# Layer three's rows of a graph kernel: scattered by the expansion and summed from plain loads, with the key scatters spread over two node products and a layer norm

**Trace summary.** How to read it: one execution, slowest core, us unless ns; L and a number is a source line. 1 busy time by engine, 2 the same in 40 slices (tenths; PEclk the granted TensorE clock), 3 DMA queues, 4 the chain that set the end, 5 groups by cost and what they waited for, 6 DMA issues and landing times. The chain is left out here.

```text
span 18902.1 us, 333620 instructions
## 1 busy us (share of the span) xinstructions
PE 11316.2 (60%) x72558; PEld 8597.6 (45%) x72559; DVE 10279.5 (54%) x36111; ACT 4453.3 (24%) x11901; POOL 9045.6 (48%) x10035
## 2 busy tenths in 40 slices
PE   6555555555544666666586666655555665557886
PEld 5333333333333555555475444442223554336776
DVE  9555555555551333333564777773345554777776
ACT  0111111111110222222211342005400112555665
POOL 0555666555562555555674344540263344553332
PEclk9676677666665666666555566765555555557887
DMA  9522222222213222222433698766642777885454
GB/s 378 209 64 64 64 63 64 64 67 61 63 58 64 56 57 57 57 57 57 73 58 36 227 307 283 216 190 215 200 127 69 222 230 222 262 259 178 172 172 140
DMA packets 2144090, 2589.10 MB, mean 137 GB/s; under 512 B 892242, under 2 KB 1761563, under 8 KB 2143939
## 3 DMA queue, kind: packets, MB, share of 16 engines
q1 hardware_dynamic: 1748902, 1741.10, 31.4%
q0 software_dynamic: 353792, 654.90, 11.7%
q10 hardware_dynamic: 41244, 191.56, 2.6%
HBM read 1738.16 MB, written 848.30 MB: 137 GB/s over the span
## 5 line engine op out<-in xcount | busy, mean ns | idle before, releaser
L565 POOL DMA_INDIRECT edges_by_dst<-rec,pos x1568 | 1538.0, 981 | 2027.1 <-DVE rec L500 1577.6
L983 POOL DMA_INDIRECT sc_rows<-src_table,sc_idx x1664 | 1581.7, 951 | 1470.2 <-DVE sc_tp L1081 820.7
L565 POOL DMA_INDIRECT edges_by_cell<-rec,pos x1568 | 1549.2, 988 | 528.9 <-issue 527.4
L1719 PE MATMUL ex_rows<-table,ex_oh 128*128 x6528 | 1177.8, 349 | 830.4 <-DVE ex_oh L1687 406.7
L1805 PE MATMUL gs_part<-gs_rows,gs_oh 128*128 128x192 bf16 x6528 | 1093.2, 329 | 789.5 <-DVE gs_oh L1778 403.9
L1033 PE MATMUL sc_loc<-dst_table,sc_ohT 128*128 x3328 | 772.2, 405 | 1137.7 <-ACT sc_ohT L999 1090.8
L1767 POOL DMA_INDIRECT gs_rows<-rows_by_src,chunk_read_by_src x1088 | 1072.3, 986 | 759.5 <-PE gs_part L1805 441.2
L2213 PE MATMUL at_part<-cell_edge_term,key_in_block 128*66 128x128 f32 x8704 | 1229.6, 306 | 251.0 <-issue 211.5
L1719 PEld LDWEIGHTS ex_rows<-table,ex_oh 128*128 128x128 bf16 x6528 | 755.2, 132 | 1252.9 <-issue 1213.7
L2213 PEld LDWEIGHTS at_part<-cell_edge_term,key_in_block 128*66 128x66 f32 x8704 | 1143.0, 159 | 326.4 <-issue 314.8
L529 DVE SCALAR_TENSOR_TENSOR junk<-rowb,keycol,earlier 128x128 f32<-128x128 f32 (+1 forms) x3136 | 1150.7, 413 | 199.5 <-issue 195.3
(11 more groups left out here) (394 smaller groups left out, 25919.0 us busy)
## 6 DMA issues: line engine op xcount, KB each, us to landing
ex_keys<-src_key_rows SPq DMA_DIRECT2D x1632, 128.0 KB
rows_by_src<-ex_stage SPq DMA_DIRECT2D x1088, 192.0 KB
rowb<-sort_key_rows SPq DMA_DIRECT2D x392, 512.0 KB
ex_keys<-dst_key_rows SPq DMA_DIRECT2D x1088, 128.0 KB
dst_rows_by_src<-patY ACTq DMA_DIRECT2D x1, 104448.0 KB
gs_rows<-dst_rows_by_src SPq DMA_DIRECT2D x544, 192.0 KB
scored_dst_rows_by_src<-patZ ACTq DMA_DIRECT2D x1, 71808.0 KB
scored_rows_by_src<-ex_stage SPq DMA_DIRECT2D x544, 132.0 KB
```

Of the source, the lines that this page charges most:

```text
L565: nc.gpsimd.indirect_dma_start(out=out, out_offset=bass.IndirectOffsetOnAxis(ap=pos[:, u, k, j:j + 1], axis=0), in_=row, in_offset=None).t ...
L983: nc.gpsimd.indirect_dma_start(out=rows[:, u, j, :], out_offset=None, in_=tabS, in_offset=bass.IndirectOffsetOnAxis(ap=idx[:, u, j:j + 1], ...
L1719: m = nc.tensor.matmul(rows[k][u % 2][r // 2][:, r % 2, 0:W], oh[k][:, u % 2, r * P:(r + 1) * P], t3[:, bass.ds(held[k][u], 1), :].rearran ...
```

**Timings so far.**

| what | us |
|---|---|
| time, median of three runs | 16228.7 (16223.1 to 16231.29) |
| the profiled execution, its span | 18902.1 |
| weighted sum of layer one, with 350 key scatters (profile) | 948 |
| turning of the keys, from the end of that sum to the first step after it (profile) | 10208 to 10280 |
| node product after it, `proj` (profile) | 96 |
| node product of layer two, `lin1` (profile) | 95 |
| expansion of layer two, both lists (profile) | 1175 |
| sum of layer two, both lists (profile) | 989 |
| expansion of layer three, one list (profile) | 680 |
| sum of layer three, one list (profile) | 849 |

**Task.**

```python
# layer two: sums over edges in both directions and the node itself
src_a, dst_a = concat([src, dst, loops]), concat([dst, src, loops])
h = x @ W.T + b
out = segment_sum(h[src_a] * (dinv[src_a] * dinv[dst_a])[:, None], dst_a, N)
...
# layer three: sums over edges in one direction
feat_n = feat * rsqrt(out_deg)[:, None]
h_src = feat_n[src]
copy_sum = segment_sum(h_src, dst, N)
inner_sum = segment_sum(h_src * feat_n[dst], dst, N)
rst = (copy_sum @ weight1 + inner_sum @ weight2) * rsqrt(in_deg)[:, None]
```

**Change tried.** Layer three still expands in the order by source, but the expansion scatters its rows with 544 indirect DMAs to their places in the order by destination, and the sum loads them plainly. For that it needs the inverse places, from the order by source back to the order by destination. So each key scatter carries six numbers in place of four, the two new ones being the chunk's own place in two parts, and `turn_keys` computes the inverse index (`cback`) from them with four vector steps and loads 12 bytes per chunk in place of 8. `turn_keys` moves from the end of the weighted sum to just ahead of the expansion of layer two. The 544 key scatters are spread anew: 56 beside the node tables, 90 beside the softmax, 246 in the weighted sum, 64 beside `proj`, 24 beside the layer norm and 64 beside `lin1`.

```diff
+CARGO = 6
 DUMP = 1024
 BIG = 1.0e30
...
-def layer_norm(nc, counts, D, K, name, out=None):
+def layer_norm(nc, counts, D, K, name, out=None, carrier=None, carried=0):
...
+
+            if carrier is not None:
+                @block.gpsimd
+                def _(pool):
+                    carrier.carry(pool, carried)
...
 CARRIED = 90
+LATER = 64, 24, 64
...
-                left = D.NG - carrier.sent
+                left = D.NG - carrier.sent - sum(LATER)
...
+
+                for part, pattern, first, lane in ((SLOTS, [[0, NG // 2], [P, 2]], 0, 1), (SLOTS + 1, [[1, NG // 2], [0, 2]], -(NG // 4), 0)):
+                    nc.gpsimd.iota(K.cargo[:, :, part].rearrange("p (a b) -> p a b", b=2), pattern=pattern, base=first, channel_multiplier=lane,
+                                   allow_small_or_imprecise_dtypes=True).then_inc(s_dump, 1)
...
-                nc.vector.tensor_copy(K.keyB[:, :, :], raw[:, :, :, 2])
+                nc.vector.tensor_copy(K.cargo[:, :, 0:SLOTS], raw[:, :, :, 2])
...
         pool.nop(nofuse=True)
         for g in range(self.sent, self.sent + count):
             self.nc.gpsimd.indirect_dma_start(out=self.KB, out_offset=bass.IndirectOffsetOnAxis(ap=self.K.cidx[:, g:g + 1], axis=0),
-                                              in_=self.K.keyB[:, g, :], in_offset=None).then_inc(self.s_sc, 16)
+                                              in_=self.K.cargo[:, g, :], in_offset=None).then_inc(self.s_sc, 16)
         self.sent += count
 
 
...
         s_t, s_c, s_kl = sem("tk_turned"), sem("tk_copied"), sem("tk_keys_loaded")
         s_st = [sem(f"tk_stored{u}") for u in range(deep)]
         own = [q for q in chunks if q[0] == 0]
+        shift = 2 * P * (NG // 4)
+        back = ctx.enter_context(nc.sbuf_tensor("tk_back", [P, 2, NG], F32))
+        s_made, s_key, s_back = sem("tk_chunks_numbered"), sem("tk_keys_taken"), sem("tk_back_steps")
         with nc.Block() as block:
+            @block.gpsimd
+            def _(pool):
+                nc.gpsimd.iota(back[:, 1, :], pattern=[[P, NG]], base=D.NCH + 2 * P + 1 - shift, channel_multiplier=1,
+                               allow_small_or_imprecise_dtypes=True).then_inc(s_made, 1)
+
+            @block.vector
+            def _(dve):
+                step = stepper(dve, s_back)
+                dve.wait_ge(s_kl, 16)
+                nc.vector.tensor_copy(K.keyB[:, :, :], K.cargo[:, :, 0:SLOTS]).then_inc(s_key, 1)
+                step(nc.vector.scalar_tensor_tensor(back[:, 0, :], K.cargo[:, :, SLOTS + 1], 2.0 * P, K.cargo[:, :, SLOTS], ALU.mult, ALU.add))
+                dve.wait_ge(s_made, 1)
+                step(nc.vector.scalar_tensor_tensor(back[:, 1, :], K.cargo[:, :, SLOTS], 0.0, back[:, 1, :], ALU.is_lt, ALU.mult))
+                step(nc.vector.scalar_tensor_tensor(back[:, 0, :], back[:, 0, :], float(shift), back[:, 1, :], ALU.add, ALU.add))
+                nc.vector.tensor_copy(K.cback[:, :], back[:, 0, :])
+
             @block.sync
             def _(sp):
                 sp.wait_ge(carrier.s_sc, 16 * NG)
-                sp.dma_start(K.keyB[:, :, :], KB[0:D.NCH, :].rearrange("(g p) c -> p g c", p=P)).then_inc(s_kl, 16)
+                sp.dma_start(K.cargo[:, :, :], KB[0:D.NCH, :].rearrange("(g p) c -> p g c", p=P)).then_inc(s_kl, 16)
                 for q, (k, c, w) in enumerate(chunks):
                     sp.wait_ge(s_c, q + 1)
                     sp.dma_start((K.krA, K.krB)[k][c:c + w, :], rows[0:w, q % deep, :]).then_inc(s_st[q % deep], 16)
             def _(pe):
                 for q, (k, c, w) in enumerate(chunks):
                     if q == len(own):
-                        pe.wait_ge(s_kl, 16)
+                        pe.wait_ge(s_key, 1)
                     wait(pe, s_c, q - deep + 1)
                     nc.tensor.transpose(tps[q % deep][0:w, :], (K.keyA, K.keyB)[k][:, :, :].rearrange("p g r -> p (g r)")[:, c:c + w],
                                         K.identb[:, :]).then_inc(s_t, 1)
...
     return bass.AP(tensor=at.tensor, offset=at.offset + g * (SLOTS * P), ap=[[0, P], [1, SLOTS * P]])
 
 
-def expand_rows(nc, counts, D, K, name, t3, toA, toB):
+def expand_rows(nc, counts, D, K, name, t3, toA, toB, back=False):
 
 
 
         s_oh = {k: counts.get(f"expand_onehots{k}") for k, _, _ in lists}
         s_mm = {k: counts.get(f"expand_products{k}") for k, _, _ in lists}
         s_ev = {k: counts.get(f"expand_evicted{k}") for k, _, _ in lists}
-        s_out = {k: [counts.get(f"expand_stored{k}{u}", k == 0) for u in range(RING)] for k, _, _ in lists}
+        s_out = {k: [counts.get(f"expand_stored{0 if back else k}{u}", back or k == 0) for u in range(RING)] for k, _, _ in lists}
         with nc.Block() as block:
             @block.sync
             def _(sp):
 
                 def store(i, u):
                     g = i * RING + u
-                    if toB is not None:
+                    if not back:
                         wait(sp, s_ev[1], g + 1)
                         sp.dma_start(toB[0:D.NCH, :].rearrange("(g p) c -> p g c", p=P)[:, bass.ds(g, 1), :].rearrange("p o c -> p (o c)"),
                                      stage[1][:, u, :, :].rearrange("p r c -> p (r c)")).then_inc(s_out[1][u].sem, 16)
...
                         pool.nop(nofuse=True)
                         nc.gpsimd.indirect_dma_start(out=toA, out_offset=bass.IndirectOffsetOnAxis(ap=K.cidx[:, g:g + 1], axis=0),
                                                      in_=stage[0][:, u, :, :].rearrange("p r c -> p (r c)"), in_offset=None).then_inc(s_out[0][u].sem, 16)
+                if back:
+                    for g in range(D.NG):
+                        u = g % RING
+                        wait(pool, s_ev[1], g + 1)
+                        pool.nop(nofuse=True)
+                        nc.gpsimd.indirect_dma_start(out=toB, out_offset=bass.IndirectOffsetOnAxis(ap=K.cback[:, g:g + 1], axis=0),
+                                                     in_=stage[1][:, u, :, :].rearrange("p r c -> p (r c)"), in_offset=None).then_inc(s_out[1][u].sem, 16)
 
             @block.vector
             def _(dve):
...
             finished(*[(s, 16 * n) for s in s_key[k]], (s_oh[k], D.NG), (s_mm[k], D.NG), (s_ev[k], D.NG), *[(s, 16 * n) for s in s_out[k]])
 
 
-def sum_rows(nc, counts, D, K, name, acc, fromB, fromA):
+def sum_rows(nc, counts, D, K, name, acc, fromB, fromA, direct=None):
 
 
 
     W = 3 * C
     n = D.NG // RING
-    lists = [q for q in ((0, K.keyA, fromB), (1, K.keyB, fromA)) if q[2] is not None]
+    lists = [q for q in ((0, K.keyA, fromB), (1, K.keyB, fromA), (0, K.keyA, direct)) if q[2] is not None]
+    linear = (0, direct) if direct is not None else (1, fromA)
     with ExitStack() as ctx:
         def sb(nm, s, d):
             return ctx.enter_context(nc.sbuf_tensor(f"{name}_{nm}", s, d))
         oh = {k: sb(f"oh{k}", [P, 2, P, SLOTS], BF16) for k, _, _ in lists}
         rows = {k: sb(f"rows{k}", [P, RING, SLOTS, W], BF16) for k, _, _ in lists}
         part = {k: [ctx.enter_context(nc.psum_tensor(f"{name}_part{k}{u}", [P, 1, W], F32)) for u in range(RING)] for k, _, _ in lists}
-        s_in = {k: [counts.get(f"sum_rows_in{k}{u}", k == 0) for u in range(RING)] for k, _, _ in lists}
+        s_in = {k: [counts.get(f"sum_rows_in{k if direct is None else 1}{u}", k == 0 and direct is None) for u in range(RING)] for k, _, _ in lists}
         s_oh = {k: counts.get(f"sum_onehots{k}") for k, _, _ in lists}
         s_mm = {k: counts.get(f"sum_products{k}") for k, _, _ in lists}
         s_acc = counts.get("sum_added")
         with nc.Block() as block:
             @block.sync
             def _(sp):
-                if fromA is not None:
+                k, of = linear
+                if of is not None:
                     def load(i, u):
                         g = i * RING + u
-                        wait(sp, s_mm[1], g - RING + 1)
-                        sp.dma_start(rows[1][:, u, :, :].rearrange("p r c -> p (r c)"),
-                                     fromA[0:D.NCH, :].rearrange("(g p) c -> p g c", p=P)[:, bass.ds(g, 1), :].rearrange("p o c -> p (o c)")).then_inc(s_in[1][u].sem, 16)
+                        wait(sp, s_mm[k], g - RING + 1)
+                        sp.dma_start(rows[k][:, u, :, :].rearrange("p r c -> p (r c)"),
+                                     of[0:D.NCH, :].rearrange("(g p) c -> p g c", p=P)[:, bass.ds(g, 1), :].rearrange("p o c -> p (o c)")).then_inc(s_in[k][u].sem, 16)
                     skewed(sp, n, [(3, load)])
 
             @block.gpsimd
...
         K.krB = rows_dram("src_key_rows", NG * SLOTS, P, BF16)
         kbD = rows_dram("src_block_rows", NG, P, BF16)
...
         fills = [(YB[0:NCH, :].rearrange("(p n) c -> p n c", p=P), NG, RW)]
         fills32 = [(YB3[0:NCH, :].rearrange("(p n) c -> p n c", p=P), NG, AW)]
         al_scope = ctx
-        K.spare = al_scope.enter_context(nc.sbuf_tensor("first_node", [P, max(NT, 13 * P)], F32))
```

(25 more changed lines are left out.)

**Predicted.** GpSimd's line was taken to bound the weighted sum, DMA engines to be three quarters busy in layer three's expansion, gathers to pace its sum. 130 + 300 - 60 - 10 = 360 us, scaled to 310, gave 15920 us, range 15800 to 16060.

**Outcome.** New time over old: 0.9912, so faster.

The changed kernel took 16078.4 us (median of 4 runs, 16074.09 to 16083.12) against 16225.9 us before on the same chip: ratio 0.9912, 95% interval 0.9899 to 0.9924. It is 148 us faster, where 310 us were forecast.

What follows compares the result with a forecast made beforehand.

Steps and rivals of the forecast that it cites:

- The weighted sum, forecast 130 us less: Weighted sum of layer one: 104 fewer scatters take 146 us off GpSimd's line, counted as 130 us because TensorE becomes the floor.
- The displaced scatters hidden under two node products and a layer norm, 10 us lost in turning the keys: Node products and layer norm hide the moved scatters (64 need 90 us, within a product's 95 us); key turning loses 10 us.
- The sum of layer three, forecast 300 us less: Layer three's sum: plain loads replace gathers, VectorE and TensorE alternate, and 849 us falls to 550 us, 300 us less.
- Scaling the added terms from 360 to 310 us, by 16229/18902: Whole kernel: 360 us gained in the profiled run of 18902 us, scaled to 16228.7 us timed, gives about 310 us.
- The expansion, forecast 60 us more: Layer three's expansion: 544 scatters replace plain stores, needing 661 to 838 us; 740 us taken against 680 us, 60 us lost.
- The strongest way to slower: Layer three's expansion falls to 1175 us, losing 495 us; its sum gains only 250; kernel about 16335 us; slower given 0.04.

**Why the forecast had the direction right and twice the size.**

The change made the kernel 148 us faster (16225.9 to 16078.4 us), where the forecast was 310 us. **The main cause: most of the gain comes from the spread of the key scatters (129 us, 16231.2 to 16102.4 us with layer three put back as it was), while layer three's exchange of gathers for scatters brings only 26 us (16102.4 to 16076.5 us). The sum that loses its gathers was never as long as the forecast took it to be, 707 us and not 849 us, and fell to 609 us and not to 550, so it gained 98 us where 300 were forecast; and the slower expansion took 70 to 87 us of that back.** In the other order, with the spread put back and layer three left changed, layer three brought 49 us (16238.9 to 16189.9 us, interval 29 to 67), which is also far below the forecast. Point by point:

- **The weighted sum, forecast 130 us less: right in size, its reason only in part.** It went from 949 to 827 us, 122 us. The forecast took 146 us of scatters off GpSimd's line and cut that to 130 because TensorE would become the floor. GpSimd's scatters did take 138 us less (490 to 352 us with their idle time), and its additions took 16 us more (452 to 468 us; why is open). TensorE, busy for 743 of the 827 us, came near but was not the floor: GpSimd waited only 24.7 us for the copies that follow TensorE's products, and ScalarE still waited 585.2 us for GpSimd.
- **The displaced scatters hidden under two node products and a layer norm, 10 us lost in turning the keys: right in size, not in place.** From the end of the weighted sum's additions to the first one-hot of layer two's expansion it took 333.4 us against 319.3 us, 14 us more. About 10 of them lie in the layer norm, whose 24 scatters ran 7 us longer than VectorE's own steps, and 3 in the second node product (98.1 against 94.8 us); turning the keys took about as long as before.
- **The sum of layer three, forecast 300 us less: wrong, and the step that failed.** It gained 98 us. The forecast took 849 us as its length and 1.54 us as the pace of a gather. Both were read from one profiled execution that lasted 18902 us where a timed one lasts 16229 us, and that execution was stretched there too. In a second profile of the same kernel (span 16226.5 us) the sum took 707 us and a gather 1.29 us (0.97 us busy and 0.33 us idle ahead of it). So 142 of the 300 us did not exist to be gained. A further 59 us went because the new sum takes 609 us and not 550. The forecast had named the handoffs between TensorE and VectorE and made them too small: TensorE waits 192.4 us for one-hots, VectorE 85.1 and 153.6 us for products.
- **Scaling the added terms from 360 to 310 us, by 16229/18902: wrong.** The stretch was not even. The weighted sum (948 and 949 us) and layer three's expansion (757 and 756 us) were as long in both traces; layer three's sum was 140 us longer in the first. One factor for all shrank terms that were right and left the wrong one far too large.
- **The expansion, forecast 60 us more: about right in size, from a wrong start and partly by luck.** It was read as 680 us from a window that held only 498 of 544 steps; it lasted 756 us before, and takes 826, 827 and 843 us in three traces with the scatters, 70 to 87 us more. So the forecast end of 740 us was missed by about 100 us. The forecast had put 740 between 661 us (GpSimd's issuing alone) and 838 us (1.54 us a scatter, with waits for a free buffer). That 838 lies near the measured time is luck, as the 1.54 us was the pace of a gather in the stretched trace. The waits for buffers were real: the evictions waited 304.6 and 315.8 us for scatters to land. With eight buffers in place of four between the evictions and the scatters the expansion took 715 us, less than the 756 us before the change, and the kernel 16013.2 us, a ratio of 0.9861 to the kernel before instead of 0.9912.

The Trainium skill, page Perfetto Trace Analysis, section "DMA Instruction — SWDGE (GPSIMD)", says that the profiler ends such an instruction when its descriptors have been generated, not when the data has moved. The traces agree: a scatter's row shows 0.96 us, yet the next use of its buffer, four groups of 1.5 us later, still waited for it (315.8 us over 544 groups).

The strongest way to slower that was named, the expansion falling to layer two's pace (1175 us for 544 groups), did not come: with one list in place of two it needed 826 to 843 us.

What stays open: why that one execution was stretched, in layer three's sum and elsewhere. In the sum VectorE lost 150 us to nothing that the profile names, against 9 us in the other trace, and once in eight groups it stood idle for 2.2 us.

**What to carry to other kernels.**

Compare the span of a profile with the timed runs before any row is used; where they differ, the stretch can sit in some stages and not in others, and neither the rows as they stand nor one common factor repair it. Check a window's instruction counts against the loop's count before calling it a stage. A stage that takes on hidden work ends with the longer of the two: compare the two lengths stage by stage. Moving indirect DMAs from a sum into an expansion moves GpSimd's line of them too: count what it needs where it goes (here 663 us of issuing in 715 us at best) and how many buffers its landing time holds.

**What the runs showed of the hardware.**

- Two profiled executions of the same kernel had spans of 18902.1 and 16226.5 us, with the weighted sum equal to 1 us in both and layer three's sum 140 us apart. In the longer one VectorE paused for 2.2 us once in eight groups of that sum.
- 544 gathers with 0.33 us of idle time between them ran at 1.29 us each; 544 scatters held by four buffers ran at 1.52 to 1.55 us each (826 to 843 us), and by eight at 1.31 us (715 us).
